# Sorted experts: rows scattered image by image, weights of each tile loaded by table into a ring, feature-major gate/up

**Profiler page.** One profiled execution on the slowest core, in us unless ns is written; L12 is line 12 of the kernel. 1 busy time (PEld: TensorE's weight loads), 2 busy tenths in 40 slices (PEclk: granted clock), 3 DMA queues, 4 the chain that ended last, 5 costly groups with the idle time before them and its releaser, 6 DMA issues.

```text
span 1421.1 us, 26143 instructions
## 1 busy us (share of the span) xinstructions
PE 1117.3 (79%) x8654; PEld 801.6 (56%) x8694; DVE 747.9 (53%) x2200; ACT 528.7 (37%) x1234; POOL 345.8 (24%) x559
## 2 busy tenths in 40 slices
PE   5999999999877986777777777777775505999993
PEld 3677767777653444555545555555553403777772
DVE  6668666866631444565656565656665411333334
ACT  2355335534512322343535353435353401433330
POOL 0000000000013066151525152516160062222221
PEclk9999999999977997989999999889997756999997
DMA  9500000000017985000000000000000092111114
GB/s 333 132 2 7 6 3 4 6 6 0 6 46 219 402 319 106 1 1 1 0 0 0 0 0 0 0 0 0 0 0 0 12 297 70 45 45 45 50 50 144
DMA packets 38846, 83.80 MB, mean 59 GB/s; under 512 B 4064, under 2 KB 28288, under 8 KB 36512
## 3 DMA queue, kind: packets, MB, share of 16 engines
q1 hardware_dynamic: 34208, 73.68, 16.3%
q0 software_dynamic: 4608, 9.74, 2.4%
HBM read 67.33 MB, written 16.07 MB: 59 GB/s over the span
## 4 chain that ended last, share of the span: by engine, by line
issue 33%; PE 33%; DVE 14%; POOL 10%; ACT 5%; DMA 4%; POOLq 0%; DVEq 0%; SPq 0%; ACTq 0%
PE bank L1528 4%; PE bank L1657 3%; PE bank L539 3%; PE bank L1556 3%; PE bank L557 3%; PE bank L599 2%; DMA R<-in_ffn_gu 2%; POOL sorted_x L970 2%; PE bank L1682 2%; POOL rstd L890 2%; POOL token_y L978 2%; DVE neg_max L635 2%; PE bank L728 2%; POOL R L938 1%; PE bank L735 1%
## 5 line engine op out<-in xcount | busy, mean ns | idle before, releaser
L664 ACT ACTIVATE R<-bank,neg_max 128x128 f32<-128x128 f32 (+2 forms) x576 | 187.0, 404 | 94.0 <-DVE neg_max L635 93.8
L938 POOL TENSOR_SCALAR R<-cf,ids_rel 128x128 bf16<-128x128 f32 x288 | 190.0, 676 | 0.1
L889 POOL TENSOR_TENSOR rstd<-mean_var,cf 128x2 f32<-128x2 f32 x32 | 6.3, 196 | 653.9 <-DVE mean_var L788 653.9
L635 DVE TENSOR_REDUCE neg_max<-bank 128x2 f32<-128x352 f32 (+2 forms) x216 | 129.9, 611 | 49.6 <-PE bank L522 41.2
L539 PE MATMUL bank<-cf,R 128*128 128x128 f32 x864 | 138.4, 284 | 21.6 <-ACT R L673 15.5
L1742 PE MATMUL bank<-R,xsT 96*128 x384 | 131.4, 496 | 1.0 <-ACT xsT L1067 1.0
L539 PEld LDWEIGHTS bank<-cf,R 128*128 128x128 f32 x864 | 97.3, 145 | 38.5 <-issue 15.3
L686 ACT ACTIVATE R<-bank 128x1024 bf16<-128x1024 bf16 x72 | 69.4, 1017 | 109.6 <-PE bank L493 109.6
L1742 PEld LDWEIGHTS bank<-R,xsT 96*128 96x128 f32 x384 | 73.9, 194 | 47.8 <-issue 4.6
L1528 PE MATMUL bank<-R 64*116 64x256 f32 (+1 forms) x512 | 97.6, 399 | 0.0
L493 PE MATMUL bank<-cb,R 128*128 128x128 bf16 x1008 | 71.2, 239 | 21.8 <-DVE R L478 21.8
(11 more groups left out here) (240 smaller groups left out, 1991.8 us busy)
## 6 DMA issues: line engine op xcount, KB each, us to landing
R<-in_ffn_gu SPq DMA_DIRECT2D x16, 1392.0 KB, 8.0
R<-in_ffn_dn SPq DMA_DIRECT2D x16, 768.0 KB, 5.7
R<-in_L_ffn_w_gate_up SPq DMA_DIRECT2D x2, 4608.0 KB
sorted_x<-cmp SPq DMA_DIRECT2D x2, 2328.0 KB, 31.4
xs_words<-sorted_x SPq DMA_DIRECT2D x48, 97.0 KB
R<-in_L_ffn_w_down SPq DMA_DIRECT2D x1, 4608.0 KB
R<-token_y SPq DMA_DIRECT2D x8, 384.0 KB, 5.9
rows<-R SPq DMA_DIRECT2D x8, 224.0 KB, 2.1
```

The source lines that it names most:

```text
L635: nc.vector.tensor_reduce(neg_max[:, u % 4, 0:g], score_bank(a, u)[:, 0:g * kw].rearrange("p (g k) -> p g k", g=g), AX, ALU.max, negate=Tr ...
L664: ins = nc.scalar.activation(probs[:, u % 3, g * kw:(g + 1) * kw], score_bank(a, u)[:, g * kw:(g + 1) * kw], ACT.Exp, bias=neg_max[:, u % ...
L938: ins = nc.gpsimd.tensor_scalar(comb_s[:, t, j, :], cst("iota_tok"), ids_rel[:, j:j + 1], None, ALU.is_equal)
```

**Timings so far.**

| | before |
|---|---|
| measured, median of three (lowest to highest) | 1426.78 us (1421.33 to 1430.33) |
| the profiled execution: own time, span | 1422.94 us, 1421.1 us |
| TensorE, VectorE, ScalarE, GpSimd busy, share of the span | 79%, 53%, 37%, 24% |
| TensorE busy, 1140 to 1180 us | 0 of 40 us |
| first gate/up product of F starts | 1190.08 us |
| TensorE busy, 1200 to 1380 us | all of it, at full granted clock |
| second output store of a turn of F, one turn and the next | 1204.64 us, 1213.23 us |
| DMA in stage B, 430 to 440 us and 470 to 480 us | 193 GB/s, 413 GB/s |
| loads and stores of the whole execution | 83.80 MB |

**Task.**

```python
def moe_ffn(x2d, w_router, w_gate_up, w_down):       # x2d (2048, 192)
    probs = softmax(x2d @ w_router, axis=-1)         # E = 16
    vals, idx = top_k(probs, 2)
    vals = vals / sum(vals, axis=-1, keepdims=True)
    combine = sum(one_hot(idx, E) * vals[..., None], axis=1)
    out = zeros_like(x2d)
    for e in range(E):
        gate, up = split(x2d @ w_gate_up[e], 2, axis=-1)      # (192, 2 * 384)
        h = silu(gate) * up
        out = out + combine[:, e:e + 1] * (h @ w_down[e])     # (384, 192)
    return out
...
out = h + moe_ffn(rms_norm(h, norm2_w), ...)
```

**Modification.**

- `sorted_x` gets a region of 2048 rows for each expert (258 floats a row in place of 194), so a row's place depends only on the expert and on the number of earlier tokens that chose it. The places of an image are worked out at the end of its router (`ranks`, `sorted_rows`), and GpSimd scatters the image's rows during the next image (`c_scatter`).
- All regions are filled with an empty row, 4.2 MB behind each image of stage A.
- After C a table says for each of the 48 tiles which expert (`tile_ei`) and which block of `sorted_x` (`tile_bi`) it has. SyncE reads both and loads rows and weights for each tile (885 KB of weights), into rings of six.
- Gate/up has the weights as the stationary operand and the turned rows as the moving one, so the product comes out features by tokens and needs no turning. The 192 input features are taken as 128 (full height) and 64 (gate in the lower, up in the upper half of the array).
- A turn still has two tiles; the row and weight loads run up to six tiles ahead. TensorE's order in a turn: both gate/up products of the next pair, turn the rows of the pair after it, both down products. The loop's body holds twelve tiles.

```diff
+            sp.dma_start(sx[NBLOCK - 1], empty).then_inc(s("zeroed"), 16)
             with sp.Fori(0, B) as i:
                 sp.wait_ge(s("a_row"), i + 1)
                 sp.dma_start(rows0_t[bass.ds(i, 1), :, :, :].rearrange("a p t c -> (a p) t c"), row0)\
                     .then_inc(s("row_stored"), 16)
+                sp.dma_start(sz[bass.ds(i, 1)].rearrange("a p n c -> (a p) n c"),
+                             empty.unsqueeze(1).to_broadcast([P, E1 * REG // B, ROW1])).then_inc(s("zeroed"), 16)
...
+            def load_weights(t, j, ready=lambda: None):
+                expert = sp.value_load(tile_ei[0:1, bass.ds(t, 1)], min_val=0, max_val=E1 - 1)
+                ready()
+                sp.dma_start(w1_ring[j], d["ffn1_w"][bass.ds(expert, 1)].rearrange("a p w -> (a p) w"))\
+                    .then_inc(s(f"w1_loaded{j}"), 16)
...
+            sp.wait_ge(s("e_tiles"), 1)
+            load_weights(0, 0)
+            sp.wait_ge(s("scattered"), 64 * (B + 1))
+            for t in range(WRING):
+                load_rows(t, t)
+            for t in range(1, WRING):
+                load_weights(t, t)
...
+            def f_body(n, more):
+                for j in range(0, TURN, 2):
+                    for r in range(2):
+                        if more or j + r + 4 + WRING < TURN:
+                            rows_ahead(n * TURN + j + r + 4, (j + r + 4) % WRING)
+                    for r in range(2):
+                        t = n * TURN + j + r
+                        if more or j + r + WRING < TURN:
+                            load_weights(t + WRING, (j + r) % WRING, lambda: sp.wait_ge(s("f_y"), t + 1))
...
+            def c_scatter(i):
+
+                pool.wait_ge(s("c_slots"), i + 1)
+                nc.gpsimd.tensor_tensor(scratch[:, 24:25], cst("back"), cst("back"), ALU.add).then_inc(s("c_go"), 1)
+                for k in range(2):
+                    for t in range(2):
+                        pool.indirect_dma_start(out=sorted_x[:, :],
+                                                out_offset=bass.IndirectOffsetOnAxis(slots_i[:, k, t:t + 1], 0),
+                                                in_=m_row[:, t, :], in_offset=None).then_inc(s("scattered"), 16)
...
-            for n in range(NT):
-                for k in range(2):
-                    pool.indirect_dma_start(out=sorted_x[:, :],
-                                            out_offset=bass.IndirectOffsetOnAxis(slots_i[:, k, n:n + 1], 0),
-                                            in_=m_all[:, n, :], in_offset=None).then_inc(s("scattered"), 16)
...
+                def sorted_rows():
...
+                    dve.wait_ge(s("c_rank"), i + 1)
+                    link(nc.vector.tensor_tensor(slot_g[:, :, :], two(S0[:, 0:2 * E1]),
+                                                 cst("regions").unsqueeze(1).to_broadcast([P, 2, E1]), ALU.add))
...
+                    nc.vector.tensor_copy(slots_i[:, :, :], slots[:, 0:2, :]).then_inc(s("c_slots"), 1)
...
+            def f_gate_up(t, j, n):
                 for r in range(2):
...
+                    pe.wait_ge(s(f"w1_loaded{(j + r) % WRING}"), 16 * (n * (TURN // WRING) + (j + r) // WRING) + 16)
+                    w = w1_ring[(j + r) % WRING]
+                    for part in range(2):
+                        for c in range(DC1):
+                            nc.tensor.matmul(GU[r][part][:, c * P:(c + 1) * P],
+                                             w[:, part * FF + c * P:part * FF + (c + 1) * P],
+                                             xsT[:, r, 0, :], start=(c == 0), stop=False)
                 for r in range(2):
...
+                    w = w1_ring[(j + r) % WRING]
+                    for c in range(DC1):
+                        for part in range(2):
+                            ins = nc.tensor.matmul(GU[r][part][:, c * P:(c + 1) * P],
+                                                   w[half(part), 2 * FF + c * P:2 * FF + (c + 1) * P],
+                                                   xsT[half(part), r, 1, :], start=False, stop=(c == DC1 - 1))
+                    ins.then_inc(s("f_gu"), 1)
+
+            def f_down(t, j):
+                for r in range(2):
+                    w = w1_ring[(j + r) % WRING]
+                    for c in range(DC1):
+                        ins = nc.tensor.matmul((M0, M1)[r][:, 0:C], h1[:, (j + r) % 4, c * P:(c + 1) * P],
+                                               w[:, GUW1 + c * C:GUW1 + (c + 1) * C], start=(c == 0), stop=(c == DC1 - 1))
+                    ins.then_inc(s("f_y"), 1)
...
             def f_body(n, more):
...
+                for j in range(0, TURN, 2):
+                    t = n * TURN + j
+                    pe.wait_ge(s("f_h"), t + 2)
+                    if more or j + 2 < TURN:
+                        pe.wait_ge(s("f_xTc"), t + 4)
+                        f_gate_up(t + 2, j + 2, n)
+                    for r in (4, 5):
+                        if more or j + r < TURN:
+                            f_xT(t + r, j + r, n * (TURN // WRING) + (j + r) // WRING)
+                    pe.wait_ge(s("f_yc"), t + 2)
+                    f_down(t, j)
+            turns(pe, NSORT // TURN, f_body)
```

More of the change, by code:

```diff
@@ L45 @@
 RING = 2
+REG = TOK // P
+NBLOCK = E1 * REG + 1
+WRING = 6
+TURN = 12
+TOKC, FIRST, ROW1 = C + KH, C + KH + 1, C + KH + 2
 GUW0 = 6 * I0
 DNW0 = 2 * DC0 * C
+GUW1 = 3 * FF
+W1 = GUW1 + DC1 * C
+RALL = 33792
 F32 = mybir.dt.float32
@@ L71 @@
 NCF = _lay(CF, [("ident", P), ("iota_slot", CAP), ("iota_tok", P), ("cos", 2 * HD), ("sin", 2 * HD),
-                ("tiles", 16), ("sorted", NSORT), ("half", 2), ("neg", 6), ("back", 1), ("place", NT + 2), ("experts", E1), ("spread", P)])
+                ("tiles", 16), ("sorted", NSORT), ("half", 2), ("neg", 6), ("back", 1), ("place", NT + 2), ("experts", E1), ("spread", P), ("regions", E1), ("limit", 2), ("dump", 4)])
 NCB = _lay(CB, [("identb", P), ("tri", P), ("ones", P), ("mask_n", 4 * KW0), ("mask_w", 512),
@@ L204, in build @@
         wr1 = sb("wr1", [KP, KC, E1])
[L208 to L213, removed]
+        R = sb("R", [P, RALL])
+        w1_ring = [R[:, j * W1:(j + 1) * W1] for j in range(WRING)]
+        low, high = [0], [RALL]
         def carve(words, at_end):
@@ L377, in build @@
         for r in range(2):
-            for n in ("ring_gu", "ring_dn", "b_gu", "b_silu", "b_h", "b_hT", "b_hTc",
-                      "f_loaded", "f_gu", "f_silu", "f_h", "f_hT", "f_hTc"):
+            for n in ("ring_gu", "ring_dn", "b_gu", "b_silu", "b_h", "b_hT", "b_hTc"):
                 s(f"{n}{r}")
+        for j in range(WRING):
+            s(f"w1_loaded{j}")
+        for j in range(WRING):
+            s(f"f_loaded{j}")
         for n in ("qkv", "read", "parts", "v", "qkT", "qkTa", "qkTd", "scores", "max", "exp", "pt", "pta", "ptd", "pv",
@@ new lines, in _, with rows_ahead @@
+            for t in range(1, WRING):
+                load_weights(t, t)
+            def rows_ahead(t, j):
+                load_rows(t + WRING, j, lambda: (sp.wait_ge(s("f_xT"), t + 1), sp.wait_ge(s("f_place"), t + 1)))
+            for t in range(4):
+                rows_ahead(t, t)
+            def f_body(n, more):
[7 more added lines that the diff above has]
+                            load_weights(t + WRING, (j + r) % WRING, lambda: sp.wait_ge(s("f_y"), t + 1))
@@ L875, in _ @@
+            turns(sp, NSORT // TURN, f_body)
+            for r in range(2):
+                sp.wait_ge(s(f"f_stored{r}"), 16 * (NSORT // 2))
             for b in range(BACK):
@@ L1064, in _, with f_rows, f_silu @@
             turns(act, B, c_body)
-            def f_rows(n):
-                act.wait_ge(s("f_xT"), n + 2)
-                nc.scalar.activation(xsT[0:KP, :, :, :], M0[0:KP, :].rearrange("p (r k t) -> p r k t", r=2, k=KC),
+            def f_rows(t, j):
+                act.wait_ge(s("f_xT"), t + 1)
+                nc.scalar.activation(xsT[:, j % 2, :, :], PT[j % 2][:, 0:2 * P].rearrange("p (k t) -> p k t", k=KC),
                                      ACT.Copy).then_inc(s("f_xTc"), 1)
-            f_rows(0)
-            def f_body(n, more):
[L1072 to L1080, removed]
+            def f_silu(t, j):
+                act.wait_ge(s("f_gu"), t + 1)
+                nc.scalar.activation(h1[:, j % 4, :], GU[j % 2][0][:, 0:FF], ACT.Silu).then_inc(s("f_silu"), 1)
+            for t in range(2):
+                f_rows(t, t)
+            for t in range(2):
+                f_silu(t, t)
+            for t in range(2, 4):
+                f_rows(t, t)
+            def f_body(n, more):
+                for j in range(0, TURN, 2):
+                    t = n * TURN + j
+                    for r in (2, 3):
+                        if more or j + r < TURN:
+                            f_silu(t + r, j + r)
+                    for r in (4, 5):
+                        if more or j + r < TURN:
+                            f_rows(t + r, j + r)
+            turns(act, NSORT // TURN, f_body)
```

(119 more changed lines are left out.)

188 lines of the change are left out of this document (87 added, 101 removed).

**After the run.** Change in run time: -3.6%.

The changed kernel takes 1369.39 us (median of four, 1366.31 to 1381.3) against 1424.05 us of the kernel before beside it. The recorded ratio is 0.9644, with a 95% interval of 0.96 to 0.9687; the two medians alone give 0.9616. The profiled execution took 1371.57 us, with a span of 1369.7 us where the one before had 1421.1 us. So 51.4 us of the span have to be found.

The account below looks back on a forecast made before the run. The prediction took scatters to hold the gap before the last expert layer and TensorE to bound its turns. Gap -33, turns -5 and zeros +8 summed to -30 us: 1392 us, between 1362 and 1425.

Parts of the forecast that it names:

- The gap: Before the last expert layer's first product: 32 GpSimd scatters fill 41 us; leaving four there takes off about 33 us.
- the mark: Start of the last expert layer's first gate/up product: forecast at about 1157 us, against 1190.1 before.
- Nothing but the scatters runs: Before the last expert layer: only GpSimd's 32 scatters were said to be active, from 1141.7 to 1182.6 us.
- The turn: Last expert layer: TensorE's turn falls from 8.6 to 8.4 us, 0.2 less, so 5 us over 24 turns.
- The sum: TensorE's turn in the last layer, added from instruction prices: 3.4 + 2.2 + 2.2 + 0.6 = 8.4 us.
- Gate/up: In a turn: 24 full-height instructions at no less than 0.14 us and 24 half-height at 0.09 us.
- Transposes: In a turn of TensorE: six of ten go, at 0.14 us each.
- Weights: In a turn: 1.77 MB of weights take 4.4 us at 413 GB/s, under the turn's length.
- The 8 us: Before layer 0's expert weights: the last of the 4.2 MB zero fills behind each image adds about 8 us.
- the slot arithmetic fits into a wait: In layer 0's images: 2 us of slot arithmetic per image fits into the wait for the projection.
- The strongest way to the other side: Turns: each of 48 gate/up instructions costs 0.18 us, turn 11.4 us, kernel near 1465 us; slower by over 1% had 0.12.

**Why the prediction had the direction and a good half of the size.**

**Main cause.** The kernel is faster because the gap in front of the last layer's expert turns shrank by 38.6 us (from the last image's residual sum to the first gate/up product: 67.2 us before, 28.6 after), and because the stretch of the turns behind it takes 17.7 us less. The gap was held open by 32 scatters of 1.27 us each on GpSimd: with 28 scatters put back behind the attention stage the first product moved from 1156.9 to 1188.5 us and the kernel from 1369.39 to 1406.56 us. In the turns two things make TensorE's work shorter, gate/up in full-height and half-height products (4.31 us a turn in place of 5.17) and six transposes fewer (0.85 us a turn), and the stream of weights gives 0.85 us a turn back.

**The gap: right in its cause, the mark in part luck.** The prediction read the scatters as the piece that ended last, kept four of them behind the last image, took 33 us off and put the first product at about 1157 us; it came at 1156.9. That is luck in part. The scatters themselves gave 35.6 us (5.3 us from the first to the end of the last, in place of 40.9). They also began 5.4 us earlier behind the last image (13.4 us after its residual sum in place of 18.8), which the prediction had no term for, and 2.4 us were lost behind them. As the stages ahead ended 5.4 us later, which the prediction counted apart, the mark came out all the same.

"Nothing but the scatters runs" in the old gap was not so: the DMA engines loaded 9.4 MB of weights in it. Streaming the weights belongs to the gain. With ten experts' weights, 8.8 MB, loaded behind the attention and none in the turns (later tiles then reuse the weights of the first six), the gap was 41.0 us long in place of 28.6, so late weights alone would have kept some 12 us (an estimate from that run). How long the gap is with the scatters moved and the old loads kept as they were was not tried.

**The turn: the step that failed.** The prediction took 8.4 us for a turn of TensorE, 0.2 less than before, and 5 us for all 24. Measured are 7.49 us from down product to down product, about 7.7 for a whole turn, and 6.76 for a turn in which nothing is waited for. From the start of one group of instructions to the start of the next, such a turn and one of the kernel before hold:

| us of TensorE in one turn | before | after, no wait |
|---|---|---|
| gate/up products | 5.17 | 4.31 (2.77 full height, 1.54 half height) |
| six transposes of the product | 0.85 | none |
| four transposes of the rows | 0.53 | 0.49 |
| down products | 2.05 | 1.96 |
| turn | 8.60 | 6.76 |

- *The sum.* The prediction added prices of single instructions to 8.4 us and set them against the measured 8.6. The same prices for the kernel before (16 x 0.333 + 12 x 0.182 + 10 x 0.14) make 8.9 (what is left of 8.6 for ten transposes is 0.11 each, not 0.14), and those for the changed kernel 8.3 before rounding. By its own prices the gain was about 0.65 us a turn, some 15 us in all, and not 5.
- *Gate/up.* "The full ones cannot go below the transposes' 0.14" was wrong: they take 2.77 / 24 = 0.115 us. The half-height ones take 1.54 / 24 = 0.064, not 0.09. That price came from a row of layer 0 that cuts off the start of its eight instructions: whole, they are busy for 1.1 us, 0.14 each with 256 columns and not 0.10. So gate/up is 4.31 us where the prediction had 24 x 0.14 + 24 x 0.09 = 5.5. The cheap halves carry it: with gate and up taken from the same half of the rows the busy time of a half-height instruction rose from 0.067 to 0.123 us; 24 x 0.056 = 1.3 us more would make 5.7 us, more than before. The Trainium skill, "TensorE: Matmul & The Clock Gate", section "The mechanism", says that matmuls in different row groups overlap, and their weight loads with them; the 0.067 against 0.123 us agree. The same page of the Trainium skill, section "LDWEIGHTS (loading the stationary operand)", says that loading depends on the columns and not on the rows; the gate/up weight loads of 64 and of 128 rows last 187 and 191 ns on the mean, and agree. The transposes' loads, also of 128 columns, last 141 ns, so here the columns are not the whole of it.
- *Transposes.* Six of ten went, at 0.14 us each, which the prediction had; they took 0.85 us of a turn before. Put back into a kernel that hardly waits they cost 0.61 us of a turn and 13.4 us in all.
- *Weights.* "4.4 us at the 413 GB/s of layer 0's experts, under the turn" compared a transfer's length with the turn and left out when the transfer is issued. TensorE's matmuls wait 15.7 us for weights in all, 12.8 of them from the first to the last down product. With no weight loads in the turns a turn takes 6.64 us in place of 7.49, so 0.85 us a turn, some 20 us, were won and given back. The cause is the order of SyncE's queue: the two weight loads stand behind two row loads, which wait for VectorE and take 1.2 us each to issue. With the weights in front the waits from the first to the last down product fell to 0.9 us and the kernel to 1356.77 us.

The errors have opposite signs: without the waits the turns would have missed by still more.

**What lies ahead: near in size, not where it was put.** The 8 us were put down to the zeros in front of layer 0's expert weights. In six profiles of kernels that are alike up to there, the last image's residual sum starts 2.1 to 7.1 us later than in the one profile of the kernel before. The residual sum of the first image of block 1, behind the zeros, starts between 0.3 us earlier and 1.9 us later in five of them (630.3 us against 629.7 in the changed kernel) and 4.6 us later in the sixth, so the zeros account for little of it. The seven images after it take 2.4 to 5.7 us longer, where the prediction said that the slot arithmetic fits into a wait. Whether that arithmetic does it was not tried, and as runs of the kernel before differ by 10 us among themselves, the size is uncertain.

**The strongest way to the other side** was that each gate/up instruction costs 0.18 us like a down instruction. The down instructions still take 0.18 us of busy time with their 192 columns, but those with 128 columns are at 0.118 to 0.129 and 0.067, so that way was not open.

**What to carry to other kernels.**

Ask of a serial piece between two stages what else would end at about the same time: here the scatters held some 32 us of the gap, and late weight loads alone would have held some 12, by the estimate above. A price per instruction, busy time divided by count, must not be added up and set against a measured turn; compare like with like, or read the turn from start to start. When a product's contraction does not fill the array's rows, lay two independent products into the two halves: it nearly halved the price of an instruction here. And when a stage's loads come from one queue, compare the time from a slot's release to the landing with the distance at which it is needed, not bytes with bandwidth: putting the loads that are waited for first in the queue was worth 12.6 us.

**What was not expected of the hardware.**

By busy time and count a full-height instruction over 128 columns (0.118 us where nothing is waited for) looks quicker than a transpose of the same shape (0.138 us where it was added). But a short block looks dear: twelve full-height instructions are busy for 1.58 us and 24 for 2.84, so each one more costs 0.105 us (an estimate, the difference by twelve), and the group behind six transposes, which are busy for 0.82 us, starts 0.65 us after them, 0.108 us each. The two cost about the same. Busy times of neighbouring groups overlap on TensorE, and a sum of them is above the turn (4.4 + 12 x 0.178 + 4 x 0.164 = 7.2 us of busy time stand in a turn of 6.76).

And behind the gap, in which TensorE had stood still for 16 us, the first turns run at the lower of the two clock levels: 0.50 was granted from 1155 to 1165 us (1.2 GHz), 0.68 from 1165 to 1170 and 1.00 from 1170 on (2.4 GHz). In the run with the half-height products in one half of the rows it was still 0.50 from 1170 to 1175 and 0.53 from 1175 to 1180, and the 24 full-height instructions of the second pair of tiles took 5.49 us in place of 2.94.
